# Gated cross-attention block with an fp8-emulated MLP: the second weight and the hidden activations in column parts, first-layer jobs moved forward, shares between GpSimd and VectorE redrawn

## The chip, the cores and the metric

The kernel runs on one NeuronCore of a Trainium2 chip. The metric is the device time of one execution in microseconds (us). The engines are called by the profile's names: PE is TensorE (PEld its weight loads), DVE is VectorE, ACT is ScalarE, POOL is GpSimd, SP is SyncE.

## What is computed

The input `x` has 512 tokens of 512 channels (two sequences of 256). The second half of the reference, where the change lies, is the MLP:

```python
X = layernorm(x + tanh(g_xattn[0]) * attention).astype(bf16)    # 512 x 512
W0d = _quant_dequant_fp8(W0)         # 1792 x 512
W1d = _quant_dequant_fp8(W1)         # 512 x 1792
D = Xd @ W0d.T + bias0               # Xd = _quant_dequant_fp8(X); 512 x 1792
D = gelu(D).astype(bf16)
E = _quant_dequant_fp8(D) @ W1d.T + bias1
x = x + tanh(g_ffn[0]) * E.astype(bf16)
# _quant_dequant_fp8: in each row, for each 128 columns: scale = max|x| / 448, q = fp8(x / scale), result q * scale
```

## The kernel before

All four operands of the two products (W0, X, W1 and the hidden activations D) take the same path of quantisation and transposition. The work is cut into 25 **groups** of eight or six 128-column chunks; a group has two **units** (of four and four chunks, or four and two), and a unit fills one PSUM bank. A group passes over all engines, in this order:

- DVE: `amax` (the largest magnitude of each chunk, line 401), `floor_amax` (410), `invert` (416) and `divide` (427), which writes the scaled values to `zz` or, for two of five groups, to the room of `cs`.
- ACT: `large` (line 612), the rounding helper `big`. It waits for `divide`, and for the transposes of four groups earlier.
- POOL: `diagonals` (line 314), diagonal matrices that carry the scales.
- POOL or DVE: `subtract` (lines 324 and 437), which writes `tt`. `SLICES` says how many of a group's two units POOL subtracts; DVE does the rest, in the groups named in `ON_DVE`. DVE does both units of the last three groups.
- PE: `turn` (lines 767 and 768), two matmuls of 128 columns for each chunk: they transpose and scale back.
- ACT: `move` (line 630), which copies a unit from PSUM to `w0t`, `xt`, `w1t` or `dt_`.

The first layer is cut into 16 **jobs** of one token tile (128 tokens) and four or two output chunks. On PE a job is a bias matmul (line 781) and four matmuls (line 790); on ACT `gelu` (line 635) follows and writes into the room of `w0s`. The second layer works group by group: `second(g)` on PE is, for the first columns of a token tile, a bias matmul (line 802), and then one matmul of 512 columns for each chunk (line 806): eight or six.

No scheduler is at work. Every engine has its own queue in program order, and the loops at the end of the kernel write the queues out. PE's loop is, for each group g: `turn(g)`, the jobs of `jobs_at[g]`, then `second(g - 1)` if the group before is one of D. ACT's loop is, for each g: `large(g + 1)`, `move(g - 1)`, then the `gelu` of the jobs of `jobs_at[g - 1]`. DVE's is `amax(g + 3)`, `invert(g + 2)`, `divide(g + 1)`, `floor_amax(g + 3)`, and `subtract(g)` where the group is in `ON_DVE`. POOL's is `diagonals(g)`, `subtract(g)`.

Before, the groups from number 9 on are the eight of W1 (each of its four row tiles with eight columns of chunks and then six) and then the eight of D (each of its four token tiles with eight and then six). Groups 0 to 8 are W0 and X. The jobs lie behind the turns of groups 6 to 17.

Of the kernel before, what the change touches and what calls it, by code (L numbers as in the profile page):

```python
# [6 lines left out]
ACT = mybir.ActivationFunctionType  # L7
# [8 lines left out]
P = 128  # L16
# [18 lines left out]
def plan(HC, IC, TT):  # L35

    half = (IC + 1) // 2 // UNIT * UNIT + (UNIT if (IC + 1) // 2 % UNIT else 0)
    parts = [(0, half), (half, IC - half)]
    w0 = [("w0", k, 0, 2 * HC) for k in range(IC // 2)]
    xg = [("x", k, 0, 2 * HC) for k in range(TT // 2)]
    w1 = [("w1", h, c, n) for h in range(HC) for c, n in parts]
    dg = [("d", i, c, n) for i in range(TT) for c, n in parts]
    groups = w0[:5] + xg + w0[5:] + w1 + dg
    units = []
    for kind, k, c0, n in groups:
        if kind in ("w0", "x"):  # L50
            units.append([(kind, 2 * k + r, 0, HC) for r in range(2)])
        else:
            units.append([(kind, k, c, min(UNIT, c0 + n - c)) for c in range(c0, c0 + n, UNIT)])
    return groups, units


def gated_ffn(nc, x, ctx_in, g_xattn, g_ffn, s1, z1, s2, z2, W0, bias0, W1, bias1, out):
# [4 lines left out]
    TT = TOK // P  # L62
    TB = S // P
    HC = H // P
    IC = I // P
    KC = K // P
    assert K == H and KC == UNIT and HC == UNIT and IC % 2 == 0 and TT % 2 == 0

    groups, units = plan(HC, IC, TT)
    G = len(groups)  # L70
    first_unit = [sum(len(u) for u in units[:g]) for g in range(G + 1)]
    D0 = next(g for g in range(G) if groups[g][0] == "d")
    XG = [g for g in range(G) if groups[g][0] == "x"]
    QW = 2 * UNIT
    INV = 1.0 / (FP8_MAX * FP8_MAX)
# [2 lines left out]
    COLS = [(c, min(UNIT, IC - c)) for c in range(0, IC, UNIT)]  # L78
    JOBS = [(i, c, w) for c, w in COLS[:2] for i in (0, 1)]
    JOBS += [(i, c, w) for c, w in COLS[2:] for i in (0, 1)]  # L80
    JOBS += [(i, c, w) for c, w in COLS for i in (2, 3)]
    unit_at = {u[0:2] if u[0] in ("w0", "x") else u: first_unit[g] + j for g in range(G) for j, u in enumerate(units[g])}
    slots = list(range(XG[0] + 1, D0 + 1))
    jobs_at = {g: [n for n in range(len(JOBS)) if n * len(slots) // len(JOBS) == g - slots[0]] for g in slots}


    LAST = G - 3
    ON_DVE = XG + [g for g in range(XG[1] + 2, LAST) if groups[g][3] == QW and (g - XG[1]) % 8 != 3] + list(range(LAST, G))
    SLICES = [(0 if g >= LAST else 1) if g in ON_DVE else 2 for g in range(G)]
    dve_before = [sum(len(units[k]) - SLICES[k] for k in ON_DVE if k < g) for g in range(G)]  # L90

# [2 lines left out]
    FILL_ATT = 4  # L94
    FILL = {2: 6, 3: 14, 4: 9}
    BIAS_AT = XG[0] - 1
    SECOND_AT = {D0 + 2 * i + 4: i for i in range(TT) if D0 + 2 * i + 4 <= G}
    MORE_BANKS = first_unit[D0 + 2]
    MOVE_FIRST = G - 1
    HALVES = [slice(0, H // 2), slice(H // 2, H)]  # L100
    assert MORE_BANKS % 2 == 0 and TT == 4

    with ExitStack() as ctx:
        def sb(name, shape, dt):
            return ctx.enter_context(nc.sbuf_tensor(name, shape, dt))

        def sem(name):
            return ctx.enter_context(nc.semaphore(name))
# [6 lines left out]
        b0s = sb("b0s", [1, I], BF16)  # L115
# [6 lines left out]
        scale_row = sb("scale_row", [1, P], BF16)  # L122
# [37 lines left out]
        dact = w0s[:, :, :].rearrange("p t h -> p (t h)")[:, 0:TT * I].rearrange("p (i n) -> p i n", i=TT)  # L160
# [13 lines left out]
        FBANKS = [fbank[:, 0, :], fbank[:, 1, :], abank[:, 0, :], abank[:, 1, :]]  # L174
# [48 lines left out]
        d_ready = sem("d_ready")  # L223
# [25 lines left out]
        def bank_of(u):  # L249

            if u < MORE_BANKS:
                return tbank[:, u % 2, :], u - 2
            n = (u - MORE_BANKS) % 4
            bank = tbank[:, n, :] if n < 2 else fbank[:, n - 2, :]
            return bank, u - 4 if u >= MORE_BANKS + 4 else MORE_BANKS - 2 + n if n < 2 else None

# [76 lines left out]
        def _(dve):  # L333
# [70 lines left out]
            def floor_amax(g):  # L404

                n = groups[g][3]
                if g >= BUFS:
                    dve.wait_ge(diag_ready, g - BUFS + 1)
                dve.wait_ge(dve_step, at_amax[g])
                dve.tensor_scalar(amf[:, g % BUFS, 0:n], am[:, g % BUFS, 0:n], AMAX_FLOOR, F16_SHIFT,  # L410
                                  ALU.max, ALU.mult).then_inc(amax_ready, 1)
# [19 lines left out]
            def subtract(g):  # L431

                dve.wait_ge(big_ready, g + 1)
                c = sum(w for _, _, _, w in units[g][:SLICES[g]])
                for _, _, _, w in units[g][SLICES[g]:]:
                    cols = slice(c * P, (c + w) * P)
                    dve.tensor_tensor(tt[:, g % BUFS, cols], ZZ[g % len(ZZ)][:, cols], big[:, g % BUFS, cols],  # L437
                                      ALU.subtract).then_inc(t_dve, 1)
                    c += w
# [114 lines left out]
            for g in range(XG[1], G):  # L554
# [6 lines left out]
                if g + 3 < G:  # L561
                    floor_amax(g + 3)
                if g in ON_DVE:
                    subtract(g)
# [6 lines left out]
        def _(act):  # L571
# [60 lines left out]
            def gelu(n):  # L632
                i, c, w = JOBS[n]
                act.wait_ge(f1_done, n + 1)
                act.activation(dact[:, i, c * P:(c + w) * P], FBANKS[n % 4][:, 0:w * P], ACT.Gelu,
                               scale=INV).then_inc(d_ready, 1)

            def second(i, cols):

                act.wait_ge(f2_done, i + 1)  # L640
                if i >= 2:
                    act.wait_ge(res_ready, i - 1)
                act.activation(eb[:, i % 2, cols], EBANKS[i % 2][:, cols], ACT.Copy, scale=INV).then_inc(e_ready, 1)  # L643
# [36 lines left out]
            for g in range(XG[1], G + 1):  # L680
# [6 lines left out]
                for n in jobs_at.get(g - 1, ()):  # L687
                    gelu(n)
                if g in SECOND_AT:
                    second(SECOND_AT[g], slice(0, H))  # L690
            for i in range(len(SECOND_AT), TT - 1):
                second(i, slice(0, H))
# [4 lines left out]
        def _(pe):  # L697
# [5 lines left out]
            def fill(n, bank, src):  # L703
                for _ in range(n):
                    pe.matmul(bank, ident[:, :], src, start=True, stop=True)  # L705
# [66 lines left out]
            def bias(n):  # L772
                _, c0, w = JOBS[n]
                if n == 0:
                    pe.wait_ge(bias_in, 2 * 16)
                    pe.wait_ge(arow_ready, B)
                if n < 4:
                    pe.wait_ge(x1_ready, n + 1)
                else:
                    pe.wait_ge(d_ready, n - 3)  # L780
                pe.matmul(FBANKS[n % 4][:, 0:w * P], scale_row[:, :], b0s[:, c0 * P:(c0 + w) * P], start=True, stop=False)

            def first(n):
                i, c0, w = JOBS[n]
                if n >= 4:
                    bias(n)
                pe.wait_ge(op_ready, max(unit_at["x", i], unit_at["w0", c0 + w - 1]) + 1)
                bank = FBANKS[n % 4][:, 0:w * P]
                for c in range(HC):
                    last = pe.matmul(bank, xt[:, c, i * P:(i + 1) * P], w0t[:, c, c0 * P:(c0 + w) * P],  # L790
                                     start=False, stop=(c == HC - 1))
                last.then_inc(f1_done, 1)

            def second(g):

                _, i, c0, n = groups[g]
                bank = EBANKS[i % 2]
                if c0 == 0:
                    pe.wait_ge(d_ready, len(JOBS))
                    if i >= 2:  # L800
                        pe.wait_ge(e_ready, i - 1)
                    pe.matmul(bank, scale_row[:, :], b1s[:, :], start=True, stop=False)
                for j, (_, _, c1, w) in enumerate(units[g]):
                    pe.wait_ge(op_ready, first_unit[g] + j + 1)
                    for c in range(c1, c1 + w):
                        last = pe.matmul(bank, dt_[:, i % 2, c, :], w1t[:, c, :], start=False, stop=(c == IC - 1))  # L806
                if c0 + n == IC:
                    last.then_inc(f2_done, 1)
# [25 lines left out]
            for g in range(2, G):  # L834
                turn(g)
                fill(FILL.get(g, 0), ebank[:, :], cl[:, 0, 0, :])
                if g == BIAS_AT:
                    for n in range(4):
                        bias(n)
                for n in jobs_at.get(g, ()):  # L840
                    first(n)
                if g > D0:
                    second(g - 1)
            second(G - 1)


# [21 lines left out]
```

## Time and profile before

| | us |
|---|---|
| median of 2 runs | 105.62 (104.83 and 106.41) |
| the profiled execution: time | 104.95 |
| its span, first to last instruction | 103.2 |
| busy in it: PE, DVE, ACT, POOL | 84.2, 87.3, 73.0, 67.7 |
| mean granted clock of TensorE | 0.967 of full speed |

The profiled execution has a time of its own, 1.75 us above its span. Busy times are sums over stages with different limits, so they do not tell by themselves what ends the kernel.

### The profile page before, as it was taken

The page shows a single profiled execution, that of the slowest core. Times are in us where ns is not written, and L with a number is a line of the kernel's source. Part 1 is how long each engine was busy: PE and PEld are TensorE (multiplying, and loading weights), DVE is VectorE, ACT ScalarE, POOL GpSimd, SP SyncE. Part 2 cuts the span into 40 slices and gives each one's busy share as a digit, 9 for nine tenths or more (in the row PEclk, how much of TensorE's full clock was granted, in tenths as well). Part 3 has the DMA queues.
Part 4 walks back from the last instruction along what each step waited for, and adds up shares of the span by engine and source line. Part 5 has one row for each costly group of instructions (what it writes and reads, how often), then busy time and mean ns, then how long its engine had stood idle before and what let it go on. Part 6 is the DMA issues. An engine that isn't in the chain of part 4 may idle for free.

```text
span 103.2 us, 1813 instructions
## 1 busy us (share of the span) xinstructions
PE 84.2 (82%) x607; PEld 54.6 (53%) x607; DVE 87.3 (85%) x181; ACT 73.0 (71%) x119; POOL 67.7 (66%) x73
## 2 busy tenths in 40 slices
PE   0019869978999696569979989999989999999960
PEld 0013524353456262358766567666566777868730
DVE  0489999999998799999999999999949999990221
ACT  5006898899980777654999799599699498654520
POOL 6143505480999345759999999999999999700000
PEclk9999999999999999755999999999999999999999
DMA  2999999910000000000000000000000000005023
GB/s 65 357 377 281 349 387 388 395 48 0 6 0 0 0 0 0 0 6 0 0 3 0 0 0 3 6 0 0 3 0 0 6 0 0 0 6 203 0 102 102
DMA packets 4857, 7.99 MB, mean 77 GB/s; under 512 B 366, under 2 KB 2415, under 8 KB 4848
## 3 DMA queue, kind: packets, MB, share of 16 engines
q1 hardware_dynamic: 4848, 7.87, 21.6%
q8 instruction: 5, 0.08, 0.4%
q14 instruction: 4, 0.03, 0.1%
HBM read 6.82 MB, written 1.05 MB: 76 GB/s over the span
## 4 chain that ended last, share of the span: by engine, by line
POOL 31%; PE 28%; issue 12%; DVE 12%; DMA 6%; ACT 4%; SPq 4%; DVEq 0%; POOLq 0%
POOL tt L324 20%; POOL diag L314 11%; PE ebank L806 7%; PE abank L806 7%; DMA cs<-in_ctx 6%; DVE xs L356 3%; PE tbank L767 2%; DVE sbank L401 2%; PE tbank L768 2%; DVE stats L347 2%; PE fbank L745 2%; ACT cl L583 2%; PE fbank L740 2%; SPq L270 2%; DVE cs L427 1%
## 5 line engine op out<-in xcount | busy, mean ns | idle before, releaser
L314 POOL TENSOR_SCALAR_AFFINE_SELECT diag<-amf 128x1024 bf16<-128x1024 f32 (+1 forms) x25 | 26.7, 1070 | 10.3 <-DVE amf L410 10.3
L324 POOL TENSOR_TENSOR tt<-zz,big 128x512 f16<-128x512 f32 (+1 forms) x23 | 25.6, 1131 | 10.7 <-ACT big L612 10.7
L767 PE MATMUL tbank<-diag,tt 128*128 128x128 bf16 x166 | 23.0, 227 | 5.6 <-DVE tt L437 1.7
L767 PEld LDWEIGHTS tbank<-diag,tt 128*128 128x128 f16 x166 | 16.4, 101 | 12.7 <-issue 6.8
L768 PE MATMUL tbank<-diag,big 128*128 128x128 bf16 x166 | 22.9, 227 | 0.0
L612 ACT ACTIVATE big<-zz 128x1024 f16<-128x1024 f32 (+1 forms) x15 | 14.9, 991 | 10.5 <-DVE zz L427 9.7
L401 DVE TENSOR_REDUCE sbank<-w0s 128x8 f32<-128x1024 bf16 (+1 forms) x15 | 17.1, 1143 | 5.0 <-DMA w0s<-in_L_ffn_W 3.5
L768 PEld LDWEIGHTS tbank<-diag,big 128*128 128x128 f16 x166 | 16.9, 102 | 0.4 <-issue 0.3
L324 POOL TENSOR_TENSOR tt<-cs,big 128x512 f16<-128x512 f32 (+1 forms) x13 | 14.8, 1153 | 0.0
L612 ACT ACTIVATE big<-cs 128x1024 f16<-128x1024 f32 (+1 forms) x10 | 10.0, 997 | 2.9 <-DVE cs L427 2.8
L790 PE MATMUL fbank<-w0t,xt 128*128 128x512 f32 x32 | 10.6, 466 | 0.0
L427 DVE SCALAR_TENSOR_TENSOR zz<-w0s,sbank 128x1024 f32<-128x1024 bf16 (+1 forms) x8 | 9.1, 1141 | 0.0
L401 DVE TENSOR_REDUCE sbank<-w1s 128x8 f32<-128x1024 bf16 (+1 forms) x8 | 8.6, 1078 | 0.0
L444 DVE SCALAR_TENSOR_TENSOR xs<-lh,th,xs 128x512 f32<-128x512 bf16 (+1 forms) x5 | 3.0, 638 | 6.2 <-ACT lh L643 6.2
L427 DVE SCALAR_TENSOR_TENSOR cs<-w0s,sbank 128x1024 f32<-128x1024 bf16 (+1 forms) x7 | 7.9, 1132 | 0.1
L790 PEld LDWEIGHTS fbank<-w0t,xt 128*128 128x128 f32 x32 | 6.5, 222 | 2.5 <-issue 1.1
L630 ACT ACTIVATE w1t<-tbank 128x512 fp32r<-128x512 f32 (+1 forms) x16 | 7.8, 545 | 0.0
L705 PE MATMUL ebank<-cl,ident 128*128 128x512 bf16 x33 | 7.8, 379 | 0.0
L790 PE MATMUL abank<-w0t,xt 128*128 128x512 f32 (+1 forms) x32 | 7.7, 362 | 0.0
L630 ACT ACTIVATE w0t<-tbank 128x512 fp32r<-128x512 f32 x14 | 7.6, 597 | 0.0
L806 PE MATMUL ebank<-w1t,dt_ 128*128 128x512 f32 x28 | 7.5, 407 | 0.0
L806 PE MATMUL abank<-w1t,dt_ 128*128 128x512 f32 x28 | 7.3, 404 | 0.0
(103 smaller groups left out, 151.4 us busy)
## 6 DMA issues: line engine op xcount, KB each, us to landing
cs<-in_ctx SPq DMA_DIRECT2D x4, 512.0 KB, 7.1
w0s<-in_L_ffn_W SPq DMA_DIRECT2D x7, 256.0 KB, 8.2
w1s<-in_L_ffn_W SPq DMA_DIRECT2D x4, 448.0 KB, 9.7
xs<-in_x SPq DMA_DIRECT2D x2, 512.0 KB, 4.7
out<-xs SPq DMA_DIRECT2D x3, 256.0 KB, 2.2
out<-xs SPq DMA_DIRECT2D x2, 128.0 KB, 1.8
prow<-in_L_xattn_x_scale SPq DMA_DIRECT2D x2, 0.0 KB
prow<-in_L_xattn_x_zp SPq DMA_DIRECT2D x2, 0.0 KB
```

The costliest lines, as they stand in the source:

```text
L314: pool.affine_select(out=diag[:, g % BUFS, 0:n, :], in_=src, compare_op=ALU.is_equal, fill=0.0, base=0, pattern=[[0, n], [-1, P]], channel ...
L324: pool.tensor_tensor(tt[:, g % BUFS, cols], ZZ[g % len(ZZ)][:, cols], big[:, g % BUFS, cols], ALU.subtract).then_inc(t_pool, 1)
L356: dve.scalar_tensor_tensor(out=xs[:, i, :], in0=FBANKS[i], scalar=att_gain[:, 0:1], in1=xs[:, i, :], op0=ALU.mult, op1=ALU.add).then_inc(x ...
L401: at_amax[g] = mark(dve.tensor_reduce(am[:, g % BUFS, 0:n], source(g).rearrange("p (c e) -> p c e", e=P), AX.X, ALU.max, apply_absolute_va ...
L427: dve.scalar_tensor_tensor(out=ZZ[g % len(ZZ)][:, 0:n * P].rearrange("p (c e) -> p c e", e=P), in0=source(g).rearrange("p (c e) -> p c e", ...
L612: act.activation(big[:, g % BUFS, 0:n], ZZ[g % len(ZZ)][:, 0:n], ACT.Copy, scale=BIG).then_inc(big_ready, 1)
L630: act.activation(dst, src, ACT.Copy).then_inc(op_ready, 1)
L705: pe.matmul(bank, ident[:, :], src, start=True, stop=True)
L767: pe.matmul(dst, tt[:, q, cols], diag[:, q, c0 + c, :], start=True, stop=False)
L768: last = pe.matmul(dst, big[:, q, cols], diag[:, q, c0 + c, :], start=False, stop=True)
L790: last = pe.matmul(bank, xt[:, c, i * P:(i + 1) * P], w0t[:, c, c0 * P:(c0 + w) * P], start=False, stop=(c == HC - 1))
L806: last = pe.matmul(bank, dt_[:, i % 2, c, :], w1t[:, c, :], start=False, stop=(c == IC - 1))
```

## The change

Four tables that set the order are changed; no operation of the MLP is added or taken away, and the loops over groups stay.

1. The order of the groups. From number 9 on: the first eight columns of chunks of the four tiles of W1 (9 to 12), the first eight of D's tiles 0 and 1 (13, 14), the last six of W1's four tiles (15 to 18), the last six of D's tiles 0 and 1 (19, 20), and then D's tiles 2 and 3 as before (21 to 24). So `second` of the first columns of tiles 0 and 1 comes after the turns of groups 14 and 15; before, it comes after those of 18 and 20.
2. The jobs. Those of token tile 2 come ahead of those of tile 3, and all lie behind the turns of eleven groups, 6 to 16. Job 15 moves from group 17 to group 16. After the first four they use three PSUM banks in turn and not four, and the bank that is left over takes the sums of tile 1.
3. The shares. In groups 9 to 20 DVE subtracts four chunks in groups 11 and 14 and the last two chunks in each of 15 to 20. Before, it subtracts four chunks in 11, 13, 15 and 19. Group 21 has four chunks on DVE before and none now.
4. The step at which ACT scales the sums of tile 0 moves from loop step 21 to 22. The step from which turns use four banks stays (unit 38, the start of group 19).

```diff
-    w1 = [("w1", h, c, n) for h in range(HC) for c, n in parts]
-    dg = [("d", i, c, n) for i in range(TT) for c, n in parts]
-    groups = w0[:5] + xg + w0[5:] + w1 + dg
+    groups = w0[:5] + xg + w0[5:]
+    for c, n in parts:
+        groups += [("w1", h, c, n) for h in range(HC)] + [("d", i, c, n) for i in range(2)]
+    groups += [("d", i, c, n) for i in range(2, TT) for c, n in parts]
...
-    JOBS += [(i, c, w) for c, w in COLS for i in (2, 3)]
+    JOBS += [(i, c, w) for i in (2, 3) for c, w in COLS]
...
-    slots = list(range(XG[0] + 1, D0 + 1))
+    slots = [XG[1] + k for k in (0, 0, 1, 1, 2, 2, 3, 4, 4, 5, 6, 6, 7, 8, 9, 10)]
+    JOB_BANK = [n if n < 4 else (n - 4) % 3 for n in range(len(JOBS))]
...
-    ON_DVE = XG + [g for g in range(XG[1] + 2, LAST) if groups[g][3] == QW and (g - XG[1]) % 8 != 3] + list(range(LAST, G))
+    ON_DVE = XG + [g for g in range(XG[1] + 2, LAST) if groups[g][3] < QW or g % 3 == 2] + list(range(LAST, G))
...
-    SECOND_AT = {D0 + 2 * i + 4: i for i in range(TT) if D0 + 2 * i + 4 <= G}
-    MORE_BANKS = first_unit[D0 + 2]
+    SECOND_AT = {D_END[i] + 3: i for i in range(TT) if D_END[i] + 3 <= G}
+    MORE_BANKS = first_unit[slots[-1] + 3]
...
                 if c0 == 0:
-                    pe.wait_ge(d_ready, len(JOBS))
+                    if i == 1:
+                        pe.wait_ge(d_ready, 4)
...
-                if g > D0:
+                if groups[g - 1][0] == "d":
                     second(g - 1)
```

**On PE.** The names: `tbank`, `fbank`, `abank` and `ebank` are PSUM banks; rows that write `tbank` from `diag` and `tt` or `big` are turns. Before, the first `second` (of group 17) stands behind the turn of group 18, when every job is done:

```order
L768 MATMUL tbank<-diag,big 128x128
L802 MATMUL ebank<-b1s,scale_row 128x512 [waits d_ready]
L806 MATMUL ebank<-w1t,dt_ 128x512 [waits op_ready]
L806 MATMUL ebank<-w1t,dt_ 128x512 x3
L806 MATMUL ebank<-w1t,dt_ 128x512 [waits op_ready]
L806 MATMUL ebank<-w1t,dt_ 128x512 x3
L767 MATMUL tbank<-diag,tt 128x128 [waits op_ready,t_pool,diag_ready]
```

Now it stands behind the turn of group 14 and job 13, ahead of the turn of group 15 (lines of the changed kernel are two or three higher):

```order
L783 MATMUL fbank<-b0s,scale_row 128x512 [waits d_ready]
L792 MATMUL fbank<-w0t,xt 128x512 [waits op_ready]
L792 MATMUL fbank<-w0t,xt 128x512 x3
L805 MATMUL ebank<-b1s,scale_row 128x512
L809 MATMUL ebank<-w1t,dt_ 128x512 [waits op_ready]
L809 MATMUL ebank<-w1t,dt_ 128x512 x3
L809 MATMUL ebank<-w1t,dt_ 128x512 [waits op_ready]
L809 MATMUL ebank<-w1t,dt_ 128x512 x3
L769 MATMUL tbank<-diag,tt 128x128 [waits op_ready,t_pool,diag_ready]
```

Nine matmuls moved ahead of that turn. The next nine, of tile 1, stand in the same way behind job 14 and ahead of the turn of group 16; job 15 follows that turn.

**On ACT**, in the same stretch (line 612 is `large`, 630 `move`, 635 `gelu`). Before, from `large(18)` to `large(21)`, the last two `gelu`, of jobs 14 and 15, stand ahead of `large(19)` and of `large(20)`:

```order
L612 ACTIVATE big<-cs 128x768 [waits tr_done,z_ready]
L630 ACTIVATE w1t<-tbank 128x4x128 [waits tr_done]
L630 ACTIVATE w1t<-tbank 128x2x128 [waits tr_done]
L635 ACTIVATE w0s<-abank 128x256 [waits f1_done]
L612 ACTIVATE big<-cs 128x1024 [waits tr_done,z_ready]
L630 ACTIVATE dt_<-tbank 128x512 [waits tr_done] x2
L635 ACTIVATE w0s<-abank 128x256 [waits f1_done]
L612 ACTIVATE big<-zz 128x768 [waits tr_done,z_ready]
L630 ACTIVATE dt_<-tbank 128x512 [waits tr_done]
L630 ACTIVATE dt_<-tbank 128x256 [waits tr_done]
L612 ACTIVATE big<-zz 128x1024 [waits tr_done,z_ready]
```

Now, from `large(17)` to `large(19)`, the `gelu` of jobs 14 and 15 stand ahead of `large(18)` and of `large(19)`:

```order
L614 ACTIVATE big<-zz 128x768 [waits tr_done,z_ready]
L632 ACTIVATE w1t<-tbank 128x4x128 [waits tr_done]
L632 ACTIVATE w1t<-tbank 128x2x128 [waits tr_done]
L637 ACTIVATE w0s<-fbank 128x512 [waits f1_done]
L614 ACTIVATE big<-cs 128x768 [waits tr_done,z_ready]
L632 ACTIVATE w1t<-tbank 128x4x128 [waits tr_done]
L632 ACTIVATE w1t<-tbank 128x2x128 [waits tr_done]
L637 ACTIVATE w0s<-abank 128x256 [waits f1_done]
L614 ACTIVATE big<-cs 128x768 [waits tr_done,z_ready]
```

What moved is one loop step: the `gelu` of a late job is now ahead of a `large` that is one group earlier, and on PE eighteen matmuls of the second layer have come ahead of those jobs' ends.

## Rows read from the trace of the kernel before

**Rows 1.** One stretch: length, busy PE, PEld, DVE, ACT, POOL, clock, DMA.

```profile
50.00:86.20 36.20, 34.51 (x288) 24.49 (x286) 34.70 (x62) 32.04 (x59) 36.20 (x36) 1.00 0.01 2
```

**Rows 2.** The chain that ended last, in order of time: start, length, what.

```profile
75.83 0.83 POOL diag L314
...
76.75 0.22 PE tbank L767
...
79.60 0.32 PE ebank L802
...
81.96 0.07 PE tbank L767
...
82.86 1.44 PE ebank L806 x6
84.31 0.07 PE fbank L767
...
84.99 0.32 PE abank L802
...
99.61 0.39 ACT lh L643
```

**Rows 3.** PE in order of time: start, length, what, shapes.

```profile
49.80 0.23 PE L767 MATMUL tbank<-diag,tt 128*128 128x128 bf16 x1
...
71.79 0.39 PE L781 MATMUL fbank<-b0s,scale_row 1*128 1x512 bf16 x1
...
73.24 0.39 PE L781 MATMUL fbank<-b0s,scale_row 1*128 1x512 bf16 x1
...
77.73 0.28 PE L781 MATMUL abank<-b0s,scale_row 1*128 1x256 bf16 x1
...
78.73 0.22 PE L767 MATMUL tbank<-diag,tt 128*128 128x128 bf16 x1
```

**Rows 4.** POOL in order of time.

```profile
54.35 0.86 POOL L314 TENSOR_SCALAR_AFFINE_SELECT diag<-amf 128x768 bf16<-128x768 f32 x1
...
62.12 1.09 POOL L314 TENSOR_SCALAR_AFFINE_SELECT diag<-amf 128x1024 bf16<-128x1024 f32 x1
63.17 1.60 POOL L324 TENSOR_TENSOR tt<-cs,big 128x512 f16<-128x512 f32 x1
64.73 0.86 POOL L314 TENSOR_SCALAR_AFFINE_SELECT diag<-amf 128x768 bf16<-128x768 f32 x1
...
72.49 1.09 POOL L314 TENSOR_SCALAR_AFFINE_SELECT diag<-amf 128x1024 bf16<-128x1024 f32 x1
73.55 2.28 POOL L324 TENSOR_TENSOR tt<-zz,big 128x512 f16<-128x512 f32 x2
75.79 0.86 POOL L314 TENSOR_SCALAR_AFFINE_SELECT diag<-amf 128x768 bf16<-128x768 f32 x1
...
86.16 3.35 POOL L314 TENSOR_SCALAR_AFFINE_SELECT diag<-amf 128x768 bf16<-128x768 f32 x3
```

**Rows 5.** Groups of instructions with shapes apart: count, busy time, mean ns.

```profile
L437 DVE TENSOR_TENSOR tt<-zz,big 128x256 f16<-128x256 f32 x1 | 1.3, 1303 | 0.0
L437 DVE TENSOR_TENSOR tt<-cs,big 128x256 f16<-128x256 f32 x1 | 0.4, 412 | 0.0
```

**Rows 6.** ACT in order of time.

```profile
78.92 0.42 ACT L635 ACTIVATE w0s<-abank 128x256 bf16<-128x256 f32 x1
79.18 0.89 ACT L612 ACTIVATE big<-zz 128x768 f16<-128x768 f32 x1
```

**Rows 7.** PE by stretches of 1 us: busy time, then the granted clock.

```profile
40.00:41.00 1.00, 0.27 (x2) 1.00 0.00 0
...
42.00:43.00 1.00, 0.36 (x4) 0.80 0.00 0
...
49.00:50.00 1.00, 1.00 (x8) 0.79 0.00 0
```

**Rows 8.** PE's first two jobs in order of time.

```profile
46.54 3.42 PE L790 MATMUL fbank<-w0t,xt 128*128 128x512 f32 x8
```

More of the change, by code:

```diff
@@ L71, in gated_ffn @@
     first_unit = [sum(len(u) for u in units[:g]) for g in range(G + 1)]
-    D0 = next(g for g in range(G) if groups[g][0] == "d")
+    D_END = [max(g for g in range(G) if groups[g][0:2] == ("d", i)) for i in range(TT)]
     XG = [g for g in range(G) if groups[g][0] == "x"]
@@ L80, in gated_ffn @@
     JOBS += [(i, c, w) for c, w in COLS[2:] for i in (0, 1)]
-    JOBS += [(i, c, w) for c, w in COLS for i in (2, 3)]
+    JOBS += [(i, c, w) for i in (2, 3) for c, w in COLS]
     unit_at = {u[0:2] if u[0] in ("w0", "x") else u: first_unit[g] + j for g in range(G) for j, u in enumerate(units[g])}
-    slots = list(range(XG[0] + 1, D0 + 1))
-    jobs_at = {g: [n for n in range(len(JOBS)) if n * len(slots) // len(JOBS) == g - slots[0]] for g in slots}
+    slots = [XG[1] + k for k in (0, 0, 1, 1, 2, 2, 3, 4, 4, 5, 6, 6, 7, 8, 9, 10)]
+    jobs_at = {g: [n for n in range(len(JOBS)) if slots[n] == g] for g in slots}
+    JOB_BANK = [n if n < 4 else (n - 4) % 3 for n in range(len(JOBS))]
+    job_before = [max((m for m in range(n) if JOB_BANK[m] == JOB_BANK[n]), default=None) for n in range(len(JOBS))]
     LAST = G - 3
-    ON_DVE = XG + [g for g in range(XG[1] + 2, LAST) if groups[g][3] == QW and (g - XG[1]) % 8 != 3] + list(range(LAST, G))
+    ON_DVE = XG + [g for g in range(XG[1] + 2, LAST) if groups[g][3] < QW or g % 3 == 2] + list(range(LAST, G))
     SLICES = [(0 if g >= LAST else 1) if g in ON_DVE else 2 for g in range(G)]
@@ L634, in gelu @@
                 act.wait_ge(f1_done, n + 1)
-                act.activation(dact[:, i, c * P:(c + w) * P], FBANKS[n % 4][:, 0:w * P], ACT.Gelu,
+                act.activation(dact[:, i, c * P:(c + w) * P], FBANKS[JOB_BANK[n]][:, 0:w * P], ACT.Gelu,
                                scale=INV).then_inc(d_ready, 1)
@@ L779, in bias @@
                 else:
-                    pe.wait_ge(d_ready, n - 3)
-                pe.matmul(FBANKS[n % 4][:, 0:w * P], scale_row[:, :], b0s[:, c0 * P:(c0 + w) * P], start=True, stop=False)
+                    pe.wait_ge(d_ready, job_before[n] + 1)
+                pe.matmul(FBANKS[JOB_BANK[n]][:, 0:w * P], scale_row[:, :], b0s[:, c0 * P:(c0 + w) * P], start=True, stop=False)
             def first(n):
@@ L787, in first @@
                 pe.wait_ge(op_ready, max(unit_at["x", i], unit_at["w0", c0 + w - 1]) + 1)
-                bank = FBANKS[n % 4][:, 0:w * P]
+                bank = FBANKS[JOB_BANK[n]][:, 0:w * P]
                 for c in range(HC):
```

## Prediction, made before the changed kernel was run

> **What bounds the kernel now.** I read the chain that ended last first. From 37 us until group 18 it runs over POOL's two lines. At 75.83 it leaves POOL's diagonals, at 76.75 it enters PE's turns, and it stays on PE until ACT takes the last sums at 99.61 [rows 2]. So there are two stages. Then I looked at busy time in the first of them: from 50.0 to 86.2 POOL is busy for all of its 36.20 us, PE for 34.51, DVE for 34.70 [rows 1]. POOL is the bound, but PE is no idle engine that could be given work for nothing: it has under 2 us free in 36. The end is then PE's own work behind POOL's last subtraction, which is over at 86.16 when POOL goes on to its last three diagonals [rows 4].
>
> The change takes 4.7 us of second-layer work out of PE's stage at the end and puts it where POOL is the bound. The question is whether PE can hold it there.
>
> **Prices.** PE, from the chain [rows 2]: a turn of eight chunks 0.90 (81.96 to 82.86), of six 0.68 (84.31 to 84.99), a `second` of eight 2.36 (79.60 to 81.96), of six 1.45 (82.86 to 84.31). A job of four chunks takes 1.45 (71.79 to 73.24), one of two chunks 1.00 (77.73 to 78.73) [rows 3]; jobs 2 and 3 have had their bias (0.32 [rows 2], row of 79.60, the same size) and take 1.13. POOL [rows 4]: a group of eight that it does alone 3.30 (72.49 to 75.79), one whose second unit DVE does 2.61 (62.12 to 64.73).
>
> The kind of group that before does not have, six chunks with the last two on DVE, has on POOL a diagonal of 0.83 (0.86, less 0.03 of overlap) and one subtraction of 1.14 (half of 2.28) [rows 4], 1.97 in all, plus what DVE's subtraction holds it up. That is between nothing and the 0.41 of DVE's own short one [rows 5]. The row nearest to it is the four-chunk case: there POOL's subtraction takes 1.60 and not 1.14 [rows 4], 0.46 more; half as many columns give about 0.27. I take 2.24, with 1.97 and 2.38 as ends.
>
> Such a stretch of 0.46 on one side has a mirror on the other. DVE's two-chunk subtraction took 0.41 us once and 1.30 us once [rows 5], the second time while POOL made its last diagonals. The Trainium skill states the rule in SBUF — State Buffer, Who interferes with whom: a VectorE instruction with two SBUF inputs and a GpSimd instruction that reads SBUF exclude each other, and the later one waits for the whole of the other. By that rule six new short subtractions on DVE would cost nearly as many waits as six long ones. The two rows agree with it.
>
> **Part 1, the load on PE up to job 15.** The turn of group 7 starts at 49.80 [rows 3], and up to there nothing is changed. From it to the end of job 15 PE now has: eight turns of eight chunks (groups 7 to 14), 7.20; two of six (15, 16), 1.36; jobs 2 and 3, 2.26; eight jobs of four chunks (4, 5, 8, 9, 10, 12, 13, 14), 11.60; four of two (6, 7, 11, 15), 4.00; two `second` of eight, 4.72. The sum is 31.14, so job 15 ends at 80.94 if PE never waits. Waits can only make that later; 80.1 would be the end if the eight-chunk turns took 0.85 and the short jobs 0.90.
>
> **Part 2, POOL if nothing held it.** Group 9 is done at 54.35 [rows 4]. Groups 10 to 14 take 3.30 + 2.61 + 3.30 + 3.30 + 2.61 = 15.12, until 69.47. Groups 15 to 18 take 4 x 2.24 = 8.96, until 78.43, and the diagonal of 19 until 79.26. Group 19's subtraction with 0.27 of hold-up, group 20, and group 21 (now all on POOL) take 1.41 + 2.24 + 3.30 = 6.95: done at 86.21. That is 86.16 again, so the new shares give and take the same on POOL. The earlier jobs and banks cost nothing on it.
>
> **Part 3, where the two meet.** POOL's subtraction of group 19 needs `large(19)`, and in ACT's queue that stands behind the `gelu` of job 15, which waits for PE. Before, that `gelu` stood ahead of `large(20)` and began at 78.92 [rows 6], 7.2 us before POOL was done with group 21 at 86.16 [rows 4]; one group less lies between the two now. Now it can begin at 80.94. It takes 0.42, and `large(19)` 0.89 [rows 6]: ready at 82.25, where POOL wanted it at 79.26. POOL stands for 3.0 us. Of the same kind, smaller and inside that figure, is `large(18)` behind the `gelu` of job 14. DVE, which does the last two chunks of 18 and 19 and queues `amax` of 22 and 23 behind them, waits for the same `large`.
>
> So the second layer that has been brought forward does not fill a gap. It stands in front of the turns and jobs of groups 15 and 16, ACT waits for these in order, and POOL waits for ACT. POOL ends group 21 at 82.25 + 6.95 = 89.20. It is of no use to PE that it then has less left to do, as the rest is serial.
>
> **Part 4, the end.** From POOL's last subtraction PE has half a turn of 21 (0.45), `second(20)` 1.45, turn 22 0.68, `second(21)` 2.36, turn 23 0.90, `second(22)` 1.45, turn 24 0.68, `second(23)` 2.36 and `second(24)` 1.45: 11.78. In before the same steps have 0.2 us of gaps. 89.20 + 11.78 + 0.2 = 101.2, against 99.61 [rows 2]: **1.6 us later**. The way behind it (last scaling, last addition, output) is unchanged. Removing the wait for all jobs ahead of the first `second` gains nothing by itself; and ACT's scaling of tile 0 one step later (0.6 us on ACT) is covered, since its bank is wanted only by `second(21)`.
>
> The profiled execution goes from 104.95 to 106.5. It lies 0.67 below the median of the two runs shown; a median should move by the same amount, from 105.62 to **107.2**. This is 1.5% more. About 2% is what a measurement of this kernel can tell from no change, so the forecast is "no change that can be told", on the slow side.
>
> **Rival A, the clock falls a second time: slower.** From 40 to 43 us PE did little (0.27, and 0.36 us busy in a us), and its granted clock went from 2.4 to 1.2 GHz in that stretch, back in the us from 49: means of 0.80 and 0.79 put the two steps at 42.6 and 49.4 [rows 7]. At the low level eight matmuls of the first layer took 3.42 us, 0.43 each [rows 8], against 0.255 in a `second` now (2.04 for eight). Once job 15 is done, the new kernel has about the same thin stretch: from 80.9 until POOL is done with 20 at 85.9 PE has four turns of six, 2.7 us of work in 5. If the clock falls there and returns after as long as the first time, some 6.8 us, PE works through about 4.2 us of its work in them and loses 2.6, of which up to 1 is covered while PE waits for POOL anyway. That gives 107.2 + 1.6 to 2.6, about 109.3. It decides if the low clock reaches past 89.2. For it: the same pattern of lone turns. Against it: jobs and fills had ended a full 2 us before the first fall, and waits here are shorter.
>
> **Rival B, the backlog does not form: a gain.** If PE is 3 us ahead of my sum at job 15, POOL is not held and ends at 86.21. Then PE ends at 86.21 + 11.78 + 0.2 = 98.2, 1.4 us earlier: 104.2. Before, PE was at 78.73 when job 15 was done with all of 17 and 18's turns but none of the second layer; it was free for about 2 us of the stretch, so 4.7 more cannot fit by these rows. For it speaks only that first-layer matmuls at the low clock may come out cheaper in another execution, which is worth up to 1.2 us. With the shortest POOL price as well (1.97 for six groups, 1.6 less) it would reach 102.6.
>
> **Rival C, DVE is the one behind.** Six short subtractions cost DVE 0.41 to 1.30 each [rows 5], 2.5 to 7.8, and three long ones fewer save 3 x 0.9. If most are at the long end, DVE is up to 5 us more loaded; its lead of two groups, about 4.5 us, hides most of it. Then another 0.5 to 1.5 comes on top: 108.2.
>
> **How the numbers follow.** Forecast 0.45 (105.9 to 108.0), A 0.22 (108.3 to 109.8), B 0.25 (102.6 to 105.0), C 0.08 (107.5 to 108.8). The bounds for 2% are 103.5 and 107.7. B lies beneath the lower one in about half of its cases: faster 0.12. Slower: all of A, three quarters of C, and 0.06 of the forecast: 0.34. The rest is 0.54. The range leaves out the outermost parts of A and B: 104.0 to 109.2.
>
> **What would show it.** Right, if in the changed profile POOL's longest waits between 75 and 83 us are on ACT's line of `large`, ACT in turn waits for PE's turns and jobs there, PE is without a gap from 50 to about 80 us and has gaps of some 4 us in sum between 80 and 89, and POOL's last subtraction ends near 89. Job 15 should end near 81. Rival A shows as a second run of fives in the clock row. If POOL's last subtraction is over by 87, parts 1 and 3 are wrong. If PE waits for DVE's `tt` in groups 15 to 20, it is C.

## The result, and the profile after

| | before | changed |
|---|---|---|
| median (lowest to highest), us | 104.71 (104.30 to 106.41), 10 runs | 106.72 (106.03 to 108.85), 11 runs |
| profiled execution: span, us | 103.2 | 104.7 |
| its busy PE, DVE, ACT, POOL, us | 84.2, 87.3, 73.0, 67.7 | 82.5, 87.9, 73.0, 67.8 |

The ratio of the changed kernel to the kernel before is 1.018 with a 95% interval of 1.014 to 1.023. Executions that lie more than 1.5% above the fastest of the same kernel count as disturbed and stand in no ratio here. The changed kernel is slower, and the interval has the 2% line inside it. More runs brought the median of before down from the 105.62 that the prediction had to 104.71.

POOL first, in order of time as in [rows 4]: start, length, and in brackets how long it stood idle before and for whom (in the changed kernel 316 is the line of the diagonals, 326 POOL's subtraction, 614 ACT's `large`).

```profile
69.52 1.05 POOL L316 TENSOR_SCALAR_AFFINE_SELECT diag<-amf 128x768 bf16<-128x768 f32 x1
70.53 1.15 POOL L326 TENSOR_TENSOR tt<-zz,big 128x512 f16<-128x512 f32 x1
71.64 0.86 POOL L316 TENSOR_SCALAR_AFFINE_SELECT diag<-amf 128x768 bf16<-128x768 f32 x1
...
73.76 0.86 POOL L316 TENSOR_SCALAR_AFFINE_SELECT diag<-amf 128x768 bf16<-128x768 f32 x1
...
78.58 1.40 POOL L326 TENSOR_TENSOR tt<-cs,big 128x512 f16<-128x512 f32 x1 [1.75 <-ACT big L614]
...
82.28 1.39 POOL L326 TENSOR_TENSOR tt<-cs,big 128x512 f16<-128x512 f32 x1 [1.49 <-ACT big L614]
...
89.07 3.89 POOL L316 TENSOR_SCALAR_AFFINE_SELECT diag<-amf 128x768 bf16<-128x768 f32 x3
```

Groups 15, 16 and 17, of six chunks with a share on DVE, take 2.12, 2.12 and 2.21 us from diagonal to diagonal (69.52, 71.64, 73.76, and 75.97 for group 18), where the prediction took 2.24. Then POOL stands idle twice for `large`, at groups 18 and 19, 3.24 us in all. From 82.28 on it has no gap. It is done with its last subtraction at 89.07, against 86.16 before [rows 4].

Whom ACT waited for, in the same stretch, shows why (632 is `move`, 637 `gelu`; the `gelu` at 81.08 is that of job 15, the `large` at 81.36 that of group 19):

```profile
75.50 0.87 ACT L632 ACTIVATE w1t<-tbank 128x512 fp32r<-128x512 f32 x2 [1.49 <-PE tbank L770]
77.17 0.60 ACT L637 ACTIVATE w0s<-fbank 128x512 bf16<-128x512 f32 x1 [0.80 <-PE fbank L792]
77.66 0.84 ACT L614 ACTIVATE big<-cs 128x768 f16<-128x768 f32 x1
79.98 0.88 ACT L632 ACTIVATE w1t<-tbank 128x512 fp32r<-128x512 f32 x2 [1.49 <-PE tbank L770]
81.08 0.39 ACT L637 ACTIVATE w0s<-abank 128x256 bf16<-128x256 f32 x1 [0.23 <-PE abank L792]
81.36 0.84 ACT L614 ACTIVATE big<-cs 128x768 f16<-128x768 f32 x1
```

Before, job 15's `gelu` stood ahead of `large(20)`. Neither it nor the copy ahead of it, shown here, had a wait on PE, and `large` began at 79.18 [rows 6]:

```profile
77.97 1.11 ACT L630 ACTIVATE dt_<-tbank 128x512 fp32r<-128x512 f32 x2
```

ACT's two waits of 1.49 us are for the turns of groups 15 and 16. On PE, in the chain that ended last (start, length), the second layer stands in front of each:

```profile
72.64 0.32 PE ebank L805
72.96 2.04 PE ebank L809 x8
...
75.68 0.32 PE fbank L783
76.00 1.13 PE fbank L792 x4
77.13 0.32 PE abank L805
77.45 2.04 PE abank L809 x8
...
80.17 0.21 PE abank L783
80.38 0.68 PE abank L792 x4
...
81.08 0.02 ACT w0s L637
...
81.36 0.43 ACT big L614
...
101.11 0.39 ACT lh L645
```

In [rows 2] the chain is on POOL until 76.65. Now it is on PE already by 72.64, and it leaves PE at 81.06, the end of job 15, for ACT. From there the profile's chain goes by ACT's copies and two turns to POOL at 86.82; POOL itself has been busy without a gap since `large` of group 19 let it go on at 82.28, so that `large` sets its end as well. ACT takes the last sums at 101.11, against 99.61 before [rows 2].

Stretches by busy time (length; busy PE, PEld, DVE, ACT, POOL; granted clock; DMA). The first three rows are of the changed kernel, the last is of the kernel before:

```profile
50.00:81.00 31.00, 30.58 (x240) 21.52 (x238) 28.65 (x53) 25.60 (x46) 29.04 (x26) 1.00 0.00 1
50.00:86.20 36.20, 33.46 (x283) 23.96 (x281) 32.61 (x60) 30.13 (x55) 32.96 (x30) 1.00 0.01 2
81.00:86.00 5.00, 2.68 (x43) 2.25 (x41) 3.77 (x7) 4.33 (x8) 3.72 (x4) 1.00 0.01 3
...
81.00:86.00 5.00, 5.00 (x43) 3.78 (x42) 5.00 (x11) 3.63 (x7) 5.00 (x6) 1.00 0.00 0
```

In the stretch of [rows 1] POOL is busy for 32.96 us of 36.20, where it had no gap before. PE is busy for 30.58 us of the first 31, and then for 2.68 of 5, where it was busy for all 5 before.

The 1.5 us from 99.61 to 101.11 have two parts. POOL's last subtraction is done 2.91 us later (89.07 for 86.16). From there to the last sums it is 12.04 us now and was 13.45. So of the 4.7 us of work that were moved, only 1.4 had lain behind POOL's last subtraction, and that is all that the end could gain.

### The profile page after: what moved, and what is told of

It is laid out like the page before. It is cut to its first block, busy times and chain, and to the rows that moved or that the text cites. A ratio compares the mean times of both kernels' runs of the same rounds, so it can differ in the third digit from the quotient of the medians.

```text
span 104.7 us, 1811 instructions
## 1 busy us (share of the span) xinstructions
PE 82.5 (79%) x607; PEld 53.4 (51%) x607; DVE 87.9 (84%) x184; ACT 73.0 (70%) x119; POOL 67.8 (65%) x70
## 4 chain that ended last, share of the span: by engine, by line
PE 39%; POOL 18%; DVE 12%; issue 10%; DMA 7%; ACT 7%; SPq 4%; POOLq 1%; DVEq 0%
POOL tt L326 11%; DMA cs<-in_ctx 7%; POOL diag L316 7%; PE abank L809 7%; PE fbank L792 6%; PE ebank L809 5%; PE tbank L769 4%; PE tbank L770 4%; PE abank L792 3%; DVE xs L358 3%; DVE sbank L403 2%; DVE stats L349 2%; ACT cl L585 2%; PE fbank L742 2%; PE fbank L783 2%
## 5 line engine op out<-in xcount | busy, mean ns | idle before, releaser
L316 POOL TENSOR_SCALAR_AFFINE_SELECT diag<-amf 128x1024 bf16<-128x1024 f32 (+1 forms) x25 | 28.0, 1124 | 9.4 <-DVE amf L412 9.4
L326 POOL TENSOR_TENSOR tt<-zz,big 128x512 f16<-128x512 f32 x21 | 24.9, 1199 | 11.6 <-ACT big L614 11.6
L769 PE MATMUL tbank<-diag,tt 128*128 128x128 bf16 x166 | 21.9, 222 | 7.2 <-DVE tt L439 2.1
L770 PE MATMUL tbank<-diag,big 128*128 128x128 bf16 x166 | 21.8, 221 | 0.0
L326 POOL TENSOR_TENSOR tt<-cs,big 128x512 f16<-128x512 f32 x12 | 14.2, 1198 | 3.2 <-ACT big L614 3.2
L792 PE MATMUL fbank<-w0t,xt 128*128 128x512 f32 (+1 forms) x40 | 11.7, 422 | 0.0
L429 DVE SCALAR_TENSOR_TENSOR cs<-w0s,sbank 128x1024 f32<-128x1024 bf16 (+1 forms) x8 | 9.1, 1140 | 0.1
L439 DVE TENSOR_TENSOR tt<-cs,big 128x512 f16<-128x512 f32 (+1 forms) x8 | 5.6, 735 | 3.6 <-ACT big L614 3.6
L792 PEld LDWEIGHTS fbank<-w0t,xt 128*128 128x128 f32 x40 | 7.3, 208 | 2.6 <-issue 0.9
L429 DVE SCALAR_TENSOR_TENSOR zz<-w0s,sbank 128x1024 f32<-128x1024 bf16 (+1 forms) x7 | 7.9, 1134 | 0.0
```

What stands on the lines that cost most here:

```text
L316: pool.affine_select(out=diag[:, g % BUFS, 0:n, :], in_=src, compare_op=ALU.is_equal, fill=0.0, base=0, pattern=[[0, n], [-1, P]], channel ...
L326: pool.tensor_tensor(tt[:, g % BUFS, cols], ZZ[g % len(ZZ)][:, cols], big[:, g % BUFS, cols], ALU.subtract).then_inc(t_pool, 1)
L429: dve.scalar_tensor_tensor(out=ZZ[g % len(ZZ)][:, 0:n * P].rearrange("p (c e) -> p c e", e=P), in0=source(g).rearrange("p (c e) -> p c e", ...
L769: pe.matmul(dst, tt[:, q, cols], diag[:, q, c0 + c, :], start=True, stop=False)
L770: last = pe.matmul(dst, big[:, q, cols], diag[:, q, c0 + c, :], start=False, stop=True)
```

## Experiments

Ratios are to the kernel before, with their 95% interval. "Both late" is the changed kernel with the two early steps of the second layer moved back; it is the first experiment. The half dose, ACT's queue in another order and the matmuls in the thin stretch start from the changed kernel, the new shares alone from the kernel before, and all others from "both late". A diff is shown against that start, with `...` for lines left out. These edits move the line numbers of what stands below them by one to three.

### Both early steps late

```diff
+    LATE = {17: 13, 18: 14}
...
-                if groups[g - 1][0] == "d":
+                if g in LATE:
+                    second(LATE[g])
+                if groups[g - 1][0] == "d" and g - 1 not in LATE.values():
                     second(g - 1)
```

> The changed kernel with its two early steps of the second layer (groups 13 and 14, 2.36 us each) put later on PE: behind the turns of groups 17 and 18, so behind job 15, and no longer ahead of the turns of 15 and 16. Nothing else differs. The backlog theory: job 15 ends at about 76.2 and not 81.0, POOL's waits of 1.75 and 1.49 us for the line of large at groups 18 and 19 are gone, POOL's last subtraction ends near 86.5 and not 89.1, and the time is 2 to 3 us below the changed kernel, 0.5 to 1.5 us below the kernel before (ratio 0.985 to 0.995). The rival that the new shares (six short subtractions on DVE) cost the time: it stays within 0.5 us of the changed kernel, ratio 1.015 to 1.02. The rival that a different clock costs it: no change either.

Measured: 103.78 us, ratio 0.990 (0.986 to 0.994). POOL's rows (317 the diagonals, 327 the subtraction):

```profile
75.96 0.86 POOL L317 TENSOR_SCALAR_AFFINE_SELECT diag<-amf 128x768 bf16<-128x768 f32 x1
76.79 1.15 POOL L327 TENSOR_TENSOR tt<-cs,big 128x512 f16<-128x512 f32 x1
77.90 1.05 POOL L317 TENSOR_SCALAR_AFFINE_SELECT diag<-amf 128x768 bf16<-128x768 f32 x1
78.92 1.16 POOL L327 TENSOR_TENSOR tt<-cs,big 128x512 f16<-128x512 f32 x1
...
86.22 3.35 POOL L317 TENSOR_SCALAR_AFFINE_SELECT diag<-amf 128x768 bf16<-128x768 f32 x3
```

From the diagonal of group 15 to that of group 18 at 75.96 the starts are those of the changed kernel to 0.07 us; then both waits are gone and POOL is done 2.85 us earlier (86.22 for 89.07). The position of 18 matmuls in PE's queue is worth 1.028, the ratio of the two kernels' ratios (1.0181 by 0.9902). The rival that puts the loss on the shares falls with it, since they are the same here. So does the one that puts it on the clock: the mean granted clock of the profiled execution is 0.977 of full speed in the changed kernel and 0.965 here, lower in the faster of the two. The same kernel was run again later with the last experiment:

> The kernel with both steps put late once more, as the base for the one with group 10 shared, on the same chip and with more rounds: ratio to the kernel before 0.988 to 0.993.

It gave 0.993 (0.989 to 0.997). It is faster than the kernel before in both, by 0.7 to 1%, clear of no change and within 2%.

### Matmuls of no use where the steps stood

```diff
+                if g in (14, 15):
+                    fill(11, ebank[:, :], cl[:, 0, 0, :])
                 if g in LATE:
```

> The kernel with the two steps put late, plus 11 matmuls of 512 columns with no use (0.215 us each, 2.37 in all) at each of the two places where the steps stood, behind job 13 and behind job 14. They wait for nothing and nobody reads them. The backlog theory in its plain form (it is PE's time there that counts, not what those steps wait for or which bank they use): POOL waits again for large at 18 and 19, 1.5 us each, its last subtraction ends near 89, and the time is that of the changed kernel or up to 1.5 us above it, as 4.7 us of work are added: ratio 1.015 to 1.035. The rival that the early steps did harm by their own waits for ACT's copies or by the bank that they hold: the fills cost less than 1 us over the kernel without them.

Measured: 107.23 us, ratio 1.024 (1.019 to 1.029). POOL's two waits are back, at the same groups and a little longer:

```profile
78.84 1.39 POOL L327 TENSOR_TENSOR tt<-cs,big 128x512 f16<-128x512 f32 x1 [2.08 <-ACT big L615]
...
82.57 1.40 POOL L327 TENSOR_TENSOR tt<-cs,big 128x512 f16<-128x512 f32 x1 [1.52 <-ACT big L615]
...
89.36 3.36 POOL L317 TENSOR_SCALAR_AFFINE_SELECT diag<-amf 128x768 bf16<-128x768 f32 x3
```

These matmuls wait for nothing and nobody waits for them. So it is PE's time at this place that costs, not what the steps wait for, their bank or their operands.

### Half the dose

The edit: `LATE = {17: 14}` in place of both, so the step of tile 0 stays early.

> Half the dose: only the step of tile 1 (group 14) is put behind the turn of group 17; that of tile 0 stays behind job 13, ahead of the turn of group 15. The backlog theory: PE is 2.36 us behind and not 4.72. Job 14 still comes behind the step of tile 0, so POOL's wait for large of group 18 stays at about 1.75 us; job 15 comes 2.4 us earlier, so the wait of 1.49 us at group 19 is gone. POOL's last subtraction ends near 87.6, and the time lies between the kernels with both late and both early, ratio 1.000 to 1.008. If instead one of the two steps carried all of the cost, the ratio would be 0.990 or 1.018.

Measured: 105.34 us, ratio 1.003 (0.999 to 1.007). POOL is done at 87.31. One of the waits is left, the first, and it has its old size:

```profile
78.29 1.40 POOL L327 TENSOR_TENSOR tt<-cs,big 128x512 f16<-128x512 f32 x1 [1.76 <-ACT big L615]
```

0.990, 1.003 and 1.018 lie nearly on a line: each step costs about 1.4%, so neither of the two carries the loss alone.

### ACT's queue in another order

```diff
+    EARLY = (18, 19, 20)
...
-                if g + 1 < G:
+                if g + 1 < G and g + 1 not in EARLY:
                     large(g + 1)
+                if g + 2 in EARLY:
+                    large(g + 2)
```

> The changed kernel with ACT's queue in another order at three places: large of groups 18, 19 and 20 stands one loop step earlier, ahead of the copies and the gelu of the step before, so that it no longer waits behind the turns and jobs of groups 15 to 17. PE's queue is as in the changed kernel. If ACT's order is the link by which the backlog reaches POOL: POOL's waits for large shrink from 3.2 us to under 1, its last subtraction ends near 87, and the time falls by 1 to 2 us against the changed kernel (ratio 0.998 to 1.008). If POOL were held by something else (the matrices of turns four groups back, DVE's scaled values), nothing changes, ratio near 1.018.

Measured: 105.48 us, ratio 1.004 (1.000 to 1.008); POOL done at 87.96. PE's queue and its load are as in the changed kernel, and half of the way from there (1.018) to both late (0.990) is made. So ACT's queue is a link, and carries about half of the loss. What is left of POOL's waits has moved (line 773 is the second matmul of a turn here):

```profile
80.65 0.86 POOL L317 TENSOR_SCALAR_AFFINE_SELECT diag<-amf 128x768 bf16<-128x768 f32 x1 [0.51 <-PE tbank L773]
82.62 1.16 POOL L327 TENSOR_TENSOR tt<-zz,big 128x512 f16<-128x512 f32 x1 [1.11 <-ACT big L615]
...
85.71 2.29 POOL L327 TENSOR_TENSOR tt<-zz,big 128x512 f16<-128x512 f32 x2 [0.70 <-ACT big L615]
```

The first wait is a new one, straight on PE: the diagonal of group 20 needs a free buffer, so it waits for the turn of group 16. Past ACT's order, the ring of four buffers is a second way by which PE's backlog reaches POOL. How the other half divides between this and the two waits for `large` that are left was not tested.

### The new shares alone

The edit: in the kernel before, the new rule for `ON_DVE` in place of the old one.

> The kernel before with only the new rule for the shares: DVE subtracts four chunks in groups 8, 11 and 17 and two in each of 10, 12, 14, 16, 18 and 20; order of groups and jobs as before. By the prediction's prices the new shares give and take the same on POOL: 5 x 3.30 + 2 x 2.61 + 6 x 2.24 = 35.2 us for groups 9 to 21 against 2 x 3.30 + 5 x 2.61 + 6 x 2.57 = 35.1 before. POOL's last subtraction then ends within 1 us of 86.2 and the time is 0 to 1.8 us above the kernel before (ratio 1.00 to 1.017). If short subtractions on DVE are dear (the prediction's rival C: 0.41 to 1.30 us each), DVE falls behind, POOL waits for DVE, and the ratio is above 1.02.

Measured: 105.37 us, ratio 1.006 (1.003 to 1.010). POOL ends at 86.51 against 86.16. Its waits there (who waited for whom: us in total, times, longest) explain more than that difference:

```profile
POOL tt L324 <- ACT big L612: 1.4, 3, 0.6
```

The shares by themselves cost 0.6% in the old order. The eight short subtractions of DVE took 0.99 and 0.74 us on average there (five that read `zz` and three that read `cs`), against 0.81 and 0.42 in the changed kernel (count, busy us, mean ns; the old order first):

```profile
L437 DVE TENSOR_TENSOR tt<-zz,big 128x256 f16<-128x256 f32 x5 | 4.9, 989 | 0.0
L437 DVE TENSOR_TENSOR tt<-cs,big 128x256 f16<-128x256 f32 x3 | 2.2, 737 | 0.0
```

```profile
L439 DVE TENSOR_TENSOR tt<-zz,big 128x256 f16<-128x256 f32 x5 | 4.0, 807 | 0.0
L439 DVE TENSOR_TENSOR tt<-cs,big 128x256 f16<-128x256 f32 x3 | 1.3, 421 | 2.8 <-ACT big L614 2.8
```

The 0.42 is in part an effect of the loss itself: two of the three began together with POOL's own subtraction, when the late `large` let both engines go on.

### The old rule for the shares in the new order

The edit: "both late" with the rule for `ON_DVE` of the kernel before.

> The kernel with both steps put late, with the rule for the shares that the kernel before had: DVE subtracts four chunks in groups 8, 10, 11, 12, 13, 14 and 21 of the new order and nothing in 9 and 15 to 20. By POOL's prices alone its groups 9 to 21 take 3.30 + 5 x 2.61 + 6 x 2.57 + 2.61 = 34.4 us against 35.2, which would be 0.8 us faster: ratio 0.982. But DVE then has five long subtractions in a row: 2.5 us for an eight-chunk group and 0.9 to 1.2 for the subtraction, 3.4 to 3.7, against 2.61 on POOL, so DVE should become the one that is waited for in groups 10 to 14 and the time rise by 1 to 2 us: ratio 1.000 to 1.010.

Measured: ratio 1.009 (1.005 to 1.014). It rests on three of the ten executions (105.42 to 105.88 us); the other seven took 107.28 to 109.59, and the median of all ten is 108.17. By POOL's prices this should have been the fastest of all. In the stretch of the five long subtractions DVE is busy without a pause (18.00 us of 18) and POOL is not (15.07), where "both late" has 16.14 and 17.60. The two rows are of these kernels, in that order:

```profile
52.00:70.00 18.00, 17.57 (x145) 12.38 (x144) 18.00 (x29) 15.91 (x29) 15.07 (x14) 1.00 0.01 1
```

```profile
52.00:70.00 18.00, 17.58 (x146) 12.35 (x145) 16.14 (x30) 16.10 (x29) 17.60 (x16) 1.00 0.00 1
```

POOL's last subtraction is done at 88.09, against 86.22 and 86.98 in "both late". So the new shares are worth 1.6 to 1.9% in the new order (1.009 by 0.993 or 0.990), although they cost 0.6% in the old one. This was run with both steps late; the old rule in the changed kernel itself was not run.

### Matmuls of no use in the thin stretch

```diff
+                if g in (17, 18, 19):
+                    pe.wait_ge(d_ready, len(JOBS))
+                    fill(4, abank[:, 0, :], cl[:, 0, 0, :])
                 if groups[g - 1][0] == "d":
```

> The changed kernel with four matmuls of no use (0.86 us) behind each of the turns of groups 17, 18 and 19, in the stretch from 81 to 86 us in which PE has little to do; they write a bank that is free once all jobs are through. They are there to keep PE active. Rival A (a second fall of the clock there costs time in part of the executions): the slowest runs of the changed kernel (up to 108.85) go away and the median falls by 0.2 to 0.5 us. If the clock plays no part there: the same time as the changed kernel or up to 0.5 us more, with the same spread.

Measured: 106.82 us (106.36 to 107.08), ratio 1.018 (1.012 to 1.025), the same as the changed kernel. In the profile PE is busy for 4.76 us of the 5 from 81 on, where it was busy for 2.68, and the granted clock is 2.4 GHz there in both. So a fall of the clock in the thin stretch is not what makes the changed kernel 1.8% slower. Its longest executions are another matter. Two of them, 108.85 and 108.42 us, have a mean granted clock of 0.936 where the profiled one has 0.977, and no trace shows where it fell. They have no counterpart in these four executions, but four are too few to say that the fills removed them; this stays open.

### Matmuls of no use at the first fall of the clock

```diff
-    FILL = {2: 6, 3: 14, 4: 9}
+    FILL = {2: 6, 3: 14, 4: 13}
+    GAP_FILL = {(5, 0): 4, (5, 1): 1, (6, 0): 3}
...
                     last.then_inc(tr_done, 1)
                     c0 += w
+                    fill(GAP_FILL.get((g, j), 0), ebank[:, :], cl[:, 0, 0, :])
```

> The kernel with both steps put late, plus twelve matmuls of no use (0.215 us each) in PE's gaps between 40 and 46 us: four before the turn of group 5, five within and behind it, three within that of group 6. If they keep the granted clock up, the first two jobs take 2.2 us and not 3.0 to 3.4. The theory that the low clock there costs little, as PE has slack before job 4 and POOL is the bound: 0 to 0.3 us faster, ratio 0.987 to 0.990. The rival that it costs what PE loses (3.4 to 6.8 us at half speed): 1 us faster or more, ratio under 0.982.

Measured: 103.72 us, ratio 0.992 (0.988 to 0.996), against 0.990 and 0.993 without the fills. The clock did stay up. PE by stretches (busy time, granted clock), then the first two jobs, which took 3.76 us in "both late" and 3.42 before [rows 8], and the next turn behind them:

```profile
40.00:43.00 3.00, 2.92 (x25) 1.00 0.00 0
43.00:46.00 3.00, 1.99 (x22) 1.00 0.03 5
46.00:50.00 4.00, 2.49 (x19) 1.00 0.01 2
```

```profile
45.95 2.09 PE L795 MATMUL fbank<-w0t,xt 128*128 128x512 f32 x8
49.54 0.22 PE L771 MATMUL tbank<-diag,tt 128*128 128x128 bf16 x1 [1.51 <-ACT xt L634]
```

The two jobs take 1.7 us less than in "both late", and nothing of it reaches the time: PE stands idle for 1.51 us right behind them, waiting for a copy of ACT.

### One more unit for DVE

The edit: "both late" with `or g == 10` in the rule for `ON_DVE`.

> The kernel with both steps put late, with one more unit given to DVE: the last four chunks of group 10. POOL's price for group 10 falls from 3.30 to 2.61. If POOL is still the bound of the first stage, its last subtraction ends up to 0.7 us earlier and the time falls by 0.2 to 0.7 us against the same kernel without it (ratio 0.984 to 0.988). If DVE, which waits for nothing but ACT there, is already as loaded as POOL, the unit's 0.9 us on DVE comes back as a wait of ACT and POOL for DVE and the time is the same or up to 0.5 us above (0.990 to 0.995).

Measured: 103.64 us, ratio 0.990 (0.986 to 0.993), beside 0.993 (0.989 to 0.997) for "both late", measured together with it. In its profile POOL is done at 85.63. The intervals overlap for most of their length; whether this unit gains anything is not settled.

## Why the prediction was right, and where a step was off

**The direction and size.** It forecast 1.5% slower and called that a change that could not be told; measured are 1.8% (1.4 to 2.3), so that it is slower can be told, though not on which side of 2% it lies. The time of 107.2 was 0.5 above the measured median, because it was set on the median of two runs; the step from one profiled execution to the other was forecast as 1.6 us and was 1.44 (104.95 to 106.39).

**Part 1, PE's load.** Job 15 was to end at 80.94 and ended at 81.06. That PE would be all but full was right: 30.58 us busy of 31. But the 0.12 is closer than the parts of the sum. Job 15, of two chunks, took 0.89 us (80.17 to 81.06), where the sum has 1.00, read from the starts of two rows; that is near 0.5 us too much for the four such jobs; and PE did wait once, for POOL's diagonal of group 10:

```profile
58.88 0.22 PE L769 MATMUL tbank<-diag,tt 128*128 128x128 bf16 x1 [0.42 <-POOL diag L316]
```

Errors of this size nearly cancel here, which is luck.

**Part 2, POOL if nothing held it.** It was to end at 86.21. "Both late" is nearest to that case and gave 86.22 in one profile and 86.98 in the other. The first agrees to the hundredth by luck: POOL was done with group 9 at 53.83 there and not at 54.35, stood for 0.40 and 0.62 us on the way, and without these waits took 31.37 us for groups 10 to 21, where the sum has 31.86. The half us too much lies in the new kind of group: groups 15 to 20 took 2.14 us each on average for the 2.24 of the sum. This part is the step that fell short: it weighed the shares by POOL's sum alone and found them of no effect. The experiments show a cost of 0.6% in one order and a gain of 1.6 to 1.9% in the other. DVE's load and its waits for POOL, which the sum for POOL leaves out, are the likely reason; the rows of the old rule show DVE full and POOL not.

**Part 3, the meeting.** `large` of group 19 began at 81.36, the figure of the prediction to the hundredth, which is luck at that precision. POOL stood 3.24 us for 3.0, but in two waits where the sum had put one. The part called the wait at group 18 smaller; it is the larger of the two. It is "inside that figure" all the same: `large(19)` alone says when POOL goes on, at 82.28, so that with no wait at group 18 the one at 19 would be longer by as much (this is worked out, not run). The half dose takes away the second wait and leaves the first. PE was to have gaps of some 4 us between 80 and 89; they were 2.7. The fills, ACT's other order and the half dose bear out the links: PE's time, ACT's queue, POOL.

**Part 4, the end.** 11.78 us plus 0.2 from POOL's last subtraction. Together 11.98; measured from 89.07 to 101.11: 12.04.

**The rivals.** B, no backlog, was given 1.4 us of gain; "both late", which has no backlog, gained 0.7 to 1.0% of 104.7, so 0.7 to 1.0 us. Its direction was right, its size somewhat high, and its condition was not met. It says that PE had all of the turn of group 18 behind it at 78.73, but that turn only began there [rows 3], so PE was less free still. Its remark that low-clock jobs could be worth up to 1.2 us is not borne out: keeping the clock up in "both late" gave nothing, as PE idled behind them. In the changed kernel it was not run, but there too PE waits at 58.88, behind these jobs and ahead of the backlog, and time saved before that would only lengthen this wait. C, DVE behind: the short subtractions took 0.42 and 0.81 us on average, the low half of the range, and between 50 and 90 us neither PE nor POOL waits for DVE. A, the second fall: PE did 2.68 us of work in the 5 that the prediction gave 2.7 for, and the granted clock stayed at 2.4 GHz in the profiled execution. For the longest executions it is open. Its price was a little low: by its own 0.43 us for 0.255, 6.8 us at the low level do 4.0 us of work and not 4.2.

## What to carry to other kernels

Before moving work of a full engine forward, add up that engine's load up to the first instruction of its queue that somebody else waits for. PE was free for 1.7 us of 36 and got 4.7 us more; its total was the same. A queue in program order makes those that wait for it stand at once, and here POOL, the bound, was behind them; at the end only 1.4 us could be gained. Moving the same work three groups later, behind the last job that others wait for, turned 1.8% of loss into 0.7 to 1% of gain. And shares between two engines should be drawn anew, and measured, with each new order: the same rule cost 0.6% in one order and gained 1.6 to 1.9% in the other.

## What the runs showed of the hardware

A subtraction on DVE and an instruction on POOL that overlap: one of the two took longer in each of these cases, and which one it was differed. The two-chunk subtraction took 0.41 us at 74.59 in the changed kernel, where it began at the same instant as POOL's subtraction, and POOL's took 1.42 in place of 1.15. At 71.69, behind a diagonal that POOL had begun at 71.64, it took 1.09:

```profile
71.69 1.09 DVE L439 TENSOR_TENSOR tt<-zz,big 128x256 f16<-128x256 f32 x1
74.59 0.41 DVE L439 TENSOR_TENSOR tt<-zz,big 128x256 f16<-128x256 f32 x1
```

In the second case the diagonal, which came first, kept its 0.86 us. The Trainium skill, SBUF — State Buffer, Who interferes with whom, says that of such a pair the one that issues first gets the shared port pair for the whole instruction and the other fully blocks. The trace agrees that one of them waits. The waits are shorter than the rest of the other's instruction: 0.27 us of the 0.41, and 0.68 (1.09 less 0.41) of the 0.81 that the diagonal still had to run.

The granted clock fell at about 42.6 us in the profiled execution before and only in the us from 45 in the changed kernel, with PE's queue the same up to there, and came back after 3.4 us in place of 6.8 (changed kernel, PE's busy time and granted clock by us).

```profile
45.00:46.00 1.00, 0.23 (x3) 0.58 0.06 16
46.00:47.00 1.00, 1.00 (x9) 0.50 0.00 0
...
48.00:49.00 1.00, 1.00 (x5) 0.71 0.00 0
49.00:50.00 1.00, 0.79 (x7) 1.00 0.00 0
```

The time of the fall is not a property of the kernel alone: over executions of the kernel before, the mean granted clock ranges from 0.946 to 0.997 of full speed. The first two jobs took 3.42 us before and 3.02 in the changed kernel, in part at the low level, and 2.09 with no fall.
